# Decoder of two layers on one core: the latent output projection moves into the quads' steps, self attention's last group is projected as rows

**Profiler page.** One profiled execution on the slowest core, in us unless ns is written; L12 is line 12 of the kernel. 1 busy time (PEld: TensorE's weight loads), 2 busy tenths in 40 slices (PEclk: granted clock), 3 DMA queues, 4 the chain that ended last, 5 costly groups with the idle time before them and its releaser, 6 DMA issues. The chain is left out here.

```text
span 3109.8 us, 48704 instructions
## 1 busy us (share of the span) xinstructions
PE 2769.8 (89%) x16162; PEld 2492.6 (80%) x16162; DVE 2064.4 (66%) x4067; ACT 1673.8 (54%) x4244; POOL 1731.5 (56%) x2153
## 2 busy tenths in 40 slices
PE   8699999775999999997699789999999996779998
PEld 7588888665788888885599678888888885669998
DVE  5478877544877888887255467767777777774334
ACT  2265666404888887775355355556656652543222
POOL 0277777402767666765145178788888886540000
PEclk9899999777999999998799899999999997889999
DMA  5545554433333323332421422221212111542101
GB/s 209 179 130 163 159 159 151 125 107 126 127 114 114 116 79 114 119 94 80 122 64 31 129 70 82 68 71 49 84 53 72 52 40 57 178 125 89 32 27 32
DMA packets 215327, 310.56 MB, mean 100 GB/s; under 512 B 47348, under 2 KB 112928, under 8 KB 212972
## 3 DMA queue, kind: packets, MB, share of 16 engines
q1 hardware_dynamic: 215084, 307.50, 31.2%
HBM read 211.07 MB, written 96.37 MB: 99 GB/s over the span
## 5 line engine op out<-in xcount | busy, mean ns | idle before, releaser
L1025 POOL TENSOR_TENSOR mh_quant_d<-mh_quant_a,mh_quant_d 128x512 f32<-128x512 f32 x208 | 277.5, 1334 | 17.4
L1100 ACT ACTIVATE mh_quant_d<-mh_quant_d 128x512 f32<-128x512 f32 x256 | 159.8, 624 | 111.9 <-POOL mh_quant_d L1025 111.6
L1019 POOL TENSOR_SCALAR mh_quant_d<-mh_quant_a 128x512 f32<-128x512 f32 x208 | 132.8, 638 | 127.9 <-DVE mh_quant_err L1003 81.8
L1003 DVE TENSOR_REDUCE mh_quant_err<-mh_quant_d 128x8 f32<-128x512 f32 x256 | 173.5, 678 | 37.8 <-ACT mh_quant_d L1100 35.9
L1745 PE MATMUL bank<-ga_eT,ga_v 128*128 128x400 f32 (+1 forms) x384 | 169.1, 523 | 29.6 <-DVE ga_zl L1931 29.4
L2442 POOL TENSOR_TENSOR fq_var<-fq_mv,eps_ln 100x1 f32<-100x1 f32 x16 | 3.7, 229 | 315.1 <-DVE fq_mv L2385 315.1
L1702 PE MATMUL bank<-ga_xt,ga_wqh 128*128 128x400 f32 x512 | 177.3, 409 | 1.6 <-DVE ga_xt L164 1.6
L1895 ACT ACTIVATE ga_e<-ga_e,ga_nm 100x361 f32<-100x361 f32 x256 | 152.8, 597 | 38.5 <-DVE ga_nm L1990 37.1
L1058 POOL TENSOR_TENSOR ga_quant_d<-ga_quant_a,ga_quant_near 128x512 f32<-128x512 f32 x128 | 165.1, 1290 | 14.0 <-DVE ga_quant_err L1003 3.5
L1891 ACT ACTIVATE ga_e<-ga_e,ga_rs 100x361 f32<-100x361 f32 x256 | 152.7, 596 | 18.8 <-DVE ga_rs L1972 18.8
L2018 POOL TENSOR_TENSOR ga_qrs<-ga_qms,minus_half 100x4 f32<-100x4 f32 x64 | 68.4, 1068 | 168.0 <-DVE ga_qms L1925 168.0
(11 more groups left out here) (427 smaller groups left out, 10463.3 us busy)
## 6 DMA issues: line engine op xcount, KB each, us to landing
keys_turned<-kv_kt SPq DMA_DIRECT2D x16, 1448.0 KB
ga_kt<-keys_turned SPq DMA_DIRECT2D x64, 362.0 KB, 2.9
ga_xt<-x_turned SPq DMA_DIRECT2D x48, 400.0 KB, 4.7
mh_xt<-x_turned SPq DMA_DIRECT2D x48, 400.0 KB
qkv<-m_rows SPq DMA_DIRECT2D x16, 1000.0 KB
kv_rows<-qkv SPq DMA_DIRECT2D x50, 320.0 KB, 3.3
raw<-x SPq DMA_DIRECT2D x64, 200.0 KB
kv_ctx<-in_ctx SPq DMA_DIRECT2D x32, 256.0 KB
```

The costliest lines, as they stand in the source:

```text
L1003: nc.vector.tensor_reduce(self.of(self.err, i)[:, s, :], self.error(i, s), AX, ALU.add).then_inc(self.summed.sem, 1)
L1025: nc.gpsimd.tensor_tensor(e, a[:], e, ALU.subtract).then_inc(self.diff.sem, 1)
L1100: nc.scalar.activation(self.error(i, s), self.error(i, s), ACT.Square).then_inc(self.squared.sem, 1)
```

**Starting point.**

| | us |
|---|---|
| time before, median of 3 runs | 3114.24 (3113.26 to 3116.59) |
| profiled execution, its time | 3111.62 |
| its span | 3109.8 |
| TensorE busy | 2769.8 |
| DVE busy | 2064.4 |
| POOL busy | 1731.5 |
| ACT busy | 1673.8 |
| mean granted TensorE clock | 0.942 of full |

**Reference program.**

```python
x = _layernorm(x + _L0_attn_ref(x, ...))   # latent attention, 16 heads of 32 + 16
x = _layernorm(x + _L0_xattn_ref(x, ctx_2048, ...))   # 16 heads, 4 groups of keys
x = _layernorm(x + _L0_ffn_ref(x, ...))
x = _layernorm(x + _L1_attn_ref(x, ...))   # causal, 16 heads of 128
x = _layernorm(x + _L1_xattn_ref(x, ctx_2048, mask))   # the "memory"
x = _layernorm(x + _L1_ffn_ref(x, ...))   # weights quantised in blocks of 64
```

**Change tried.** The stage `mla_out` and the class `Group` are gone. `kv_and_attend` gets the output weights (loaded at step 1, split at step 4), a bias tile and three row tiles of x. Its context chunks run three steps later than before (SH = 3, chunk c = s - 3 in step s), the first row loads stand ahead of the constants and contexts on SP, and there are five row buffers instead of six. Four steps after a batch's last quad (`out_at`) TensorE turns that batch of `attn`, loaded back a step earlier, and projects it at the step's end with rows as output (100 rows on partitions, 512 features as columns) into the bank of the keys; POOL adds the bias to x, DVE adds, takes the statistics a step later and normalises two steps later; SP stores x1 three steps later.

In `mha` the last group's output projection is done as rows: in step 63 TensorE puts the accumulated sums of each of the four batches into a bank by a product with the identity (`sum_so_far`) and adds heads 0 and 1 (`project_rows`), in step 64 heads 2 and 3. Rows 9 to 11 are turned back in step 64, and DVE finishes rows 9, 10 and then the quantiser there, before the lows of the last head. The step loop ends with step 64 instead of step 72; residual rows have four buffers instead of two; SP stores the last quantised weights and then rows 8 to 15 behind the loop. `project_out` and `add_out` no longer serve group 15.

Many single waits are also written as `wait_ge` where `since` stood, with the same meaning. The core of the diff:

```diff
...
-    def mla_out():
-        ph, ctx, G = "m3", ExitStack(), 4
-        wo = [sb(f"{ph}_wo{s}", [P, KC, 512], F32R, ctx) for s in "hl"]
-        w = weights( [
-            (t["L0_attn_Wo"].rearrange("(k p) n -> p k n", p=P), 2048,
-             [tuple(a[:].rearrange("p a b -> p (a b)") for a in wo)])])
-        small, small_load, small_wait = small_loads(ph, ctx, [("bo", [P, KC], F32, column(t["L0_attn_bo"], KC))])
-        keys = [("x", k) for k in range(KC)] + [("y", f) for f in range(KC)]
-        g = Group(ph, ctx, G, attn, x0, xs[1], True, keys, bank[0:4])
...
-            with pe.Fori(0, g.iters) as i:
-                g.turn_x(i)
-                g.x_ready(i)
-                g.project_out(i, wo, (g.xh, g.xl), KC)
-                g.tail_pe(i)
...
-        NT = max(NS, NQ) + 3
-        LR, OR = 6, 4
+        SH = 3
+        LR, OR, XR = 5, 4, 3
+        last_quad = [-(-S * H * (b_ + 1) // (P * QU)) - 1 for b_ in range(B)]
+        out_at = {n + 4: b_ for b_, n in enumerate(last_quad)}
+        NT = max(out_at) + 4
...
+        wo = [sb(f"{ph}_wo{s}", [P, KC, D], F32R, ctx) for s in "hl"]
+        w_out = weights([(t["L0_attn_Wo"].rearrange("(k p) n -> p k n", p=P), 2048, [flat(wo)])])
...
+            for n in range(LR):
+                load_rows(n)
             small_load()
-            load_rows(1)
-            load_ctx(2)
-            load_ctx(3)
-            for n in range(2, LR):
-                load_rows(n)
+            for s in range(4):
+                load_ctx(s)
+            for b_ in range(XR):
+                load_x(b_)
...
+                if s + 1 in out_at:
+                    b_ = out_at[s + 1]
+                    for n in range(last_quad[b_] - 3, last_quad[b_] + 1):
+                        sp.wait_ge(o_out[n % OR].sem, o_out[n % OR].upto(n // OR))
+                    since(sp, turned_a, b_ - 1)
+                    sp.dma_start(at[:], rows_of(attn, b_)).then_inc(at_in.sem, 16)
...
+                if s - 3 in out_at:
+                    b_ = out_at[s - 3]
+                    sp.wait_ge(normed.sem, normed.upto(b_))
+                    sp.dma_start(rows_of(xs[1], b_), x[b_ % XR][:]).then_inc(x_out[b_ % XR].sem, 16)
+                if s - 4 in out_at and out_at[s - 4] + XR < B:
+                    b_ = out_at[s - 4]
+                    sp.wait_ge(x_out[b_ % XR].sem, x_out[b_ % XR].upto(b_ // XR))
+                    load_x(b_ + XR)
...
+            def turn_attended(b_):
+                pe.wait_ge(at_in.sem, at_in.upto(b_))
+                since(pe, c_lo, min(NS - 1, last_quad[b_] + 5 - SH))
+                for k in range(KC):
+                    last = nc.tensor.transpose(ctx_bank[:, k * S:(k + 1) * S], at[:, k * P:(k + 1) * P], ident[0:S, 0:S])
+                last.then_inc(turned_a.sem, 1)
+            def project_out(b_):
+                pe.wait_ge(a_lo.sem, a_lo.upto(b_))
+                since(pe, k_made, min(NS - 1, last_quad[b_] + 4 - SH))
+                for k in range(KC):
+                    last = mm3(k_bank[0:S, :], ah[:, k, :], al[:, k, :], wo[0][:, k, :], wo[1][:, k, :], k == 0, k == KC - 1)
+                last.then_inc(a_full.sem, 1)
...
             for s in range(NT):
+                c = s - SH
                 if 1 <= s <= NQ:
                     turn_e(s - 1)
+                if 0 <= c + 1 < NS:
+                    turn_ctx(c + 1)
                 if s + 1 < NQ:
                     turn_qk(s + 1)
+                if c == 0:
+                    w["ready"]()
+                if 0 <= c < NS:
+                    pe.wait_ge(c_lo.sem, c_lo.upto(c))
+                    since(pe, k_made, c - 1)
+                    if s - 1 in out_at:
+                        since(pe, added, out_at[s - 1])
+                    project(c, wk, k_bank, k_full)
                 if 1 <= s <= NQ:
                     attend(s - 1)
+                if s in out_at:
+                    turn_attended(out_at[s])
                 if s < NQ:
                     score(s)
+                if 0 <= c - 2 < NS:
+                    turn_k(c - 2)
+                if 0 <= c < NS:
+                    since(pe, v_made, c - 1)
+                    project(c, wv, v_bank, v_full)
+                if s in out_at:
+                    if out_at[s] == 0:
+                        w_out["ready"]()
+                    project_out(out_at[s])
...
+            def attended_hi(b_):
+                act.wait_ge(turned_a.sem, turned_a.upto(b_))
+                since(act, a_full, b_ - 1)
+                copy_hi(ah[:], ctx_bank[:, 0:KC * S].rearrange("p (k s) -> p k s", k=KC)).then_inc(a_hi.sem, 1)
...
+            def attended_lo(b_):
+                dve.wait_ge(a_hi.sem, a_hi.upto(b_))
+                since(dve, a_full, b_ - 1)
+                sub_lo(al[:], ctx_bank[:, 0:KC * S].rearrange("p (k s) -> p k s", k=KC), ah[:]).then_inc(a_lo.sem, 1)
+            def add_x(b_):
+                r = x[b_ % XR][:]
+                dve.wait_ge(a_full.sem, a_full.upto(b_))
+                dve.wait_ge(biased.sem, biased.upto(b_))
+                nc.vector.tensor_tensor(r, k_bank[0:S, :], r, ALU.add).then_inc(added.sem, 1)
+            def variance(b_):
+                dve.wait_ge(added.sem, added.upto(b_))
+                nc.vector.bn_stats(stats[:], x[b_ % XR][:]).then_inc(stats_made.sem, 1)
+                dve.wait_ge(stats_made.sem, stats_made.upto(b_))
+                nc.vector.bn_aggr(mv[:], stats[:]).then_inc(mv_made.sem, 1)
+            def normalise(b_):
+                r = x[b_ % XR][:]
+                dve.wait_ge(rstd_made.sem, rstd_made.upto(b_))
+                nc.vector.tensor_scalar(r, r, mv[:, 0:1], rstd[:], ALU.subtract, ALU.mult).then_inc(normed.sem, 1)
...
+                if s - 1 in out_at:
+                    add_x(out_at[s - 1])
...
+                if s - 1 in out_at:
+                    variance(out_at[s - 1])
...
+                if s in out_at:
+                    attended_lo(out_at[s])
...
+                if s - 2 in out_at:
+                    normalise(out_at[s - 2])
...
+                if s - 2 in out_at:
+                    b_ = out_at[s - 2]
+                    pool.wait_ge(mv_made.sem, mv_made.upto(b_))
+                    nc.gpsimd.tensor_tensor(var[:], mv[:, 1:2], eps_ln[0:S, 0:1], ALU.add).then_inc(eps_added.sem, 1)
+                    pool.wait_ge(eps_added.sem, eps_added.upto(b_))
+                    since(pool, normed, b_ - 1)
+                    nc.gpsimd.tensor_tensor(rstd[:], var[:], minus_half[0:S, 0:1], ALU.pow).then_inc(rstd_made.sem, 1)
...
+                if s in out_at:
+                    b_ = out_at[s]
+                    r = x[b_ % XR][:]
+                    pool.wait_ge(x_in[b_ % XR].sem, x_in[b_ % XR].upto(b_ // XR))
+                    nc.gpsimd.tensor_tensor(r, r, small["bo"][:], ALU.add).then_inc(biased.sem, 1)
...
-        NT = NS + 9
+        NT = NS + 1
...
+        RES = 4
+        res = [raw_piece[k][0:S, :] for k in range(RES)]
...
+        first_row = 4 * (BG - 1)
+        tails = {GH * (NG - BG + 1) + 3 + e: [e] for e in range(first_row - 3)}
+        tails[NS] = list(range(first_row - 3, first_row))
+        row_bank = item_banks + [y_bank]
...
+            qz.store(NC - 1)
+            for e in range(first_row - 4, 4 * BG):
+                store_rows(e)
+                if e + RES - 1 < 4 * BG:
+                    sp.wait_ge(out_in[(e - 1) % RES].sem, out_in[(e - 1) % RES].upto((e - 1) // RES))
+                    load_res(e + RES - 1)
...
+            def sum_so_far(j):
+                g = NG - 1
+                pe.wait_ge(y_added.sem, y_added.upto(4 * (g - BG) + 3))
+                if j < len(item_banks):
+                    pe.wait_ge(copied_out.sem, copied_out.upto(len(items) - 1))
+                else:
+                    pe.wait_ge(y_added.sem, y_added.upto(4 * (g - 1) + 3))
+                for f in range(KC):
+                    nc.tensor.matmul(row_bank[j][0:S, f * P:(f + 1) * P], acc[groups[g][1]][:, f, cols(j)], ident[:],
+                                     start=f == 0, stop=False, skip_group_check=True)
+            def project_rows(j, h):
+                n = GH * (NG - 1) + h
+                pe.wait_ge(z_lo.sem, z_lo.upto(n))
+                pe.wait_ge(w_lo.sem, w_lo.upto(number(groups[-1][0], "o", 3)))
+                z_ = n % ZR
+                last = mm3(row_bank[j][0:S, :], zh[:, z_, cols(j)], zl[:, z_, cols(j)], wo[0][:, h, :], wo[1][:, h, :],
+                           False, h == GH - 1)
+                if h == GH - 1:
+                    last.then_inc(tail_turned.sem, 1)
...
+                for e in tails.get(n, []):
+                    turn_back(e)
+                if n == NS - 1:
+                    for j in range(G):
+                        sum_so_far(j)
+                        for h in range(2):
+                            project_rows(j, h)
...
+                if n == NS:
+                    for h in range(2, GH):
+                        for j in range(G):
```

(47 more changed lines are left out.)

456 lines of the change are left out of this document (123 added, 333 removed).

**Outcome.** The kernel now needs 1.3% less time.

The changed kernel takes 3076.99 us (median of 4 runs, 3074.16 to 3078.59) against 3115.41 us (3113.26 to 3119.13) for the kernel before on the same chip: ratio 0.9869, 95% interval 0.985 to 0.9888. That is 38.4 us faster; 49 were forecast (3065.2, range 3047 to 3090). The profiled execution took 3078.59 us, 33.0 less than the profiled one of before.

The account below looks back on a forecast made before the run. TensorE, busy 89% of the span, was taken as the bound, with idle places in the latent output stage and self attention's end. Gains of 40 + 9 = 49 us gave 3065.2 us, range 3047 to 3090 (main case 3055 to 3079, 55%).

Parts of the forecast that it names:

- (b): End of self attention: projecting the last group as rows brings nothing, late lows and buffer round trips eating it; 3074, 13%.
- (a): Behind out steps: DVE late every time, 1.5 us reaching TensorE 14 times, 18 us more than taken; 3083, 17%.
- part 1: Latent projection moved into the quads' steps: 40 us gained, worst case 14, best case 52.
- part 2: End of self attention, last group projected as rows: 9 us gained, bounds 3 and 14.
- The head: First quad steps: step 1 near 138, step 3 at 154 against 154.9; zero, within 5 us either way.
- TensorE per batch: Out steps: projection and turning add 3.2 us per batch on the path, 44.8 us for fourteen batches.
- The waits behind out steps: Steps after out steps: 0.2 us lost per batch to DVE's added work, 3 us in all, bounds 0 and 21.
- the sign named for being wrong: Quads' steps: steps after out steps longer than 9.9 us would show the prediction wrong.
- The end: Last quad steps and batch 15 alone: a 20.4 us tail, the stage ending at 672.6 against 712.79.
- rival (c): Quads' steps: late attn loads stop TensorE, 5 us in each of 16 batches, 80 us; slower at 3145, 5%.
- The estimate that the prediction set beside its sum: Last batch's tail: a 200 KB load and a store take some 2.5 us each, making it some 3 us shorter.
- rival (d): Whole change: waits and tail at their lower bounds, rows at self attention's end bound by DVE alone; 3049, 10%.

Follow-up runs that it names:

- run with one matmul: Changed kernel with the bias added earlier and one of twelve matmuls left per batch's output projection: 421.53 us for steps 6 to 48, 18.2 less than with all twelve.
- three edits to order alone: Changed kernel with the bias at the head of POOL's step, last batch projected a step earlier and last quantised weights stored late: 3058.98 us, ratio 0.9817.

**Why the prediction was right, and where it was off.**

The sign, the mechanism and the range held: 3076.99 us lies between 3055 and 3079, the main case's own range, but near its upper end, and closer to the 3074 and 3083 of rivals (b) and (a) than to 3065.2. The total alone wouldn't have told the three apart; the stretches do. The gain was 38.4 to 42.8 us by two pairs of medians, and 41.9 by the stretches (34.2 for part 1, from four starts of cross attention at 679.1 to 681.9 against three at 712.8 to 716.1, and 7.7 for part 2), where 49 were forecast. Step by step:

**The head** was right: step 1 at 137.3 (138 forecast), step 3 at 154.45 (154). Steps 3 to 5 took 2.4 us more than before where I took 1 for the splitting of the output weights; step 4, which does it, took 1.1 of that. The rest is step 3, 1.1 us long here and up to 2.5 in other executions; its cause stays open.

**TensorE per batch** was right: out steps took 12.50 us on average against 9.38, so 3.1 each and 43.8 in all, for 44.8. (The same fourteen steps took 9.31 before; by that it is 44.6, and 0.8 less for the other steps below.) I had said with it that the projection comes behind everything DVE needs, so that DVE starts the next step rested. The run with one matmul bears that out: without this cover DVE takes half of the time back. So 3.2 us is what a batch adds; it isn't what a batch would give back.

**The waits behind out steps** are the term that was mis-sized. I took 3 us, with bounds of 0 and 21; the other 28 steps took 9.1 us more. The failed sentence is the one on POOL: "If that cover were gone it would be 16 x 2.5 = 40 us, which enters no bound because 22% of POOL is free". 22% free is a mean over a step. The bias stood behind the power and the scaling of the keys, which can't begin before DVE's means, late in the step, and DVE's addition was the first thing in the next one. That cost 7.0 us. Of the chain that I did price, DVE's addition and statistics ahead of the maximum, the statistics cost nothing; the addition was moved in no run. What is left, 2.1 us, no run took apart. So the sign named for being wrong, steps behind out steps above 9.9, came true by 0.08, and it pointed at the right place. Rival (a) had the right place and the wrong engine. The slack that I set against it was a little overstated too: 29.2 and 20.6 us over 45 steps are 1.1 us a step, not 1.3.

**The end.** From step 48 to the last value matmul 25.6 us for 26.7. The tail took 21.6 us for 20.4. The twelve matmuls ran from 667.8 to 673.1 at a granted clock of 0.52, so nearly all at the 1.2 GHz level: 5.3 us for the 4.2 that I took within bounds of 4.0 and 5.2. And a term was absent: the turning of attn stood in TensorE's order behind the last keys, and those behind the quantiser's end on DVE; taking it out of there gave 3 us. Of rival (c) nothing was seen: no step waited for attn. The estimate that the prediction set beside its sum, a tail some 3 us shorter, went the wrong way. The section of the Trainium skill ("DMA: Bandwidth & Descriptors") that it rests on describes transfers issued by GpSimd, and these are issued by SP; here a load of 200 KB, with 722 KB of stores issued right behind it, took 3.2 us to the turning that waited for it (659.24 to 662.47 in the run with the last batch earlier), not 2.5.

**Part 2** was right in its mechanism and near in size: 7.7 us for 9. From copy 62 to the end of the last lows took 5.6 us longer than before (7.2 forecast), from there to the memory stage 22.3 us (19.6 forecast). DVE's 4.16 us of waiting for row 11, behind the store of the weights, is the wait that I had named as next, and moving that store gave 3.8 to 4.8 us. The pace of the rows, 11.8 us from row 11 to row 15, was 10.8 in the sum. The 3049 of rival (d) isn't the sum of its parts either: 3 or 4 us of waits, 3 of tail and 5 of rows give 3053 or 3054. Rival (b) seemed to have come true by the starts of the stages, and hadn't.

**The sum.** Part 1 was 6.5 us too good in the first pair of traces: waits 6.1, head 1.4 and tail 1.2 against 1.0 and 1.1 back from the out steps and the steps behind them. Part 2 was 1.3 too good. What lies between 41.9 and the measured 38.4 is less than the 8 us that self attention alone varies by from one execution to the next.

**What to carry to other kernels.**

The free share of an engine says nothing of when it is free. Of a small operation moved into a full step, ask when its inputs come, what stands ahead of it in that engine's queue, and when its user needs it; if its inputs are early, put it ahead of everything that waits. Where a change is worth some us and the stage behind it idles now and then, compare stretches of the trace with each other and over two executions, not the starts of stages: here a gain of 7.7 us was hidden whole behind a clock that fell at other times. And last steps of a loop are worth an order of their own: three edits to order alone, with no work removed, gave 17 to 18 us.

**What the runs showed of the hardware.**

The granted clock behind the same idle gap differs between executions of the same program: 0.74 and 0.51 in the kernel before, 0.50 and 1.00 in the changed one. In fourteen traces the same work, from copy 0 to copy 62, took 799.8 to 812.1 us, while the quads' steps, where TensorE is never idle for long, repeated to 0.3 us in five traces.

An operation of POOL can hold up a small one of DVE. The scaling of the maximum (`kv_nm`, 128x4) takes 0.17 us at best and 1.29 at worst. The worst, in the changed kernel, with POOL's operation beside it:

```profile
246.39 1.29 POOL L744 TENSOR_TENSOR kv_quant_d<-kv_quant_a,kv_quant_d 128x512 f32<-128x512 f32 x1
246.42 1.29 DVE L1266 TENSOR_SCALAR kv_nm<-kv_mx 128x4 f32<-128x4 f32 x1
```

DVE's operation starts 0.03 us behind POOL's and ends with it. It isn't alone: of the 50 in the changed kernel's trace 27 took over 0.2 us, and each of these ended within 0.06 us of an operation of POOL; in the trace before there were 24 such. The Trainium skill ("SBUF — State Buffer", section "Who interferes with whom") states that the two engines share a pair of ports as an exclusive lock when DVE's operation runs in a mode that uses both ports, which `tensor_scalar` can, and that the second one then waits for the whole of the first. These rows agree, with 1.12 us for an operation of 0.17; which mode it ran in no trace shows. How often the two meet depends on when they come: the median of the 50 was 0.171 us before, 0.241 in the changed kernel, and 0.171 again with the bias ahead, where POOL has the same operations. What that costs in the steps wasn't tried by itself.
